# A two-layer network with edge attention and experts on one core: scores scattered through DRAM, the self-edge merge in the window, expert quarters cut into parts

## The edit

It does six things, in both layers.

- The target's score of each edge is no longer found by comparison. GpSimd scatters the scores `ad` of each of the 64 tiles into one of four DRAM tables (`spots`, `SPOTS` = 4, each row 16 bytes) at the place of the tile's first edge; SP reads the four tables back, VectorE keeps of each place the table that belongs to it (`own`, `owned`, `starts`) and spreads the score to the following edges of the same target with a scan. Zeros are written to the tables at the layer's start (`blanks`).
- Row targets are computed in a function `targets()` after each sort, with the comparison in two halves; the first stands ahead of the rounds.
- `ROUNDS1` = 0: the exchange unit, sort, targets, scatters and gathers stand ahead of all four rounds.
- Self edges alone start the running state (weight 1); clamped edges are merged in the window, with their exponential in ScalarE's looped quarters (`IN_CLAMPED`).
- Quarters are divided: `fourths` issues one matmul of `up` or two of `down`. Each exchange group has two such parts; the numbers of quarters in the other places change. The histogram takes two columns of edges in a matmul (128 weights and 256 columns instead of 128 and 64); the two useful blocks of the result are added by two transposing matmuls at the end.
- The tail's order puts stored blocks ahead of each direct pair.

```diff
-ROUNDS1 = 2
+ROUNDS1 = 0
-LOOK = 42
+SPOTS = 4
-PRE_ROUND = 11
-PRE_LATE = 14
-PRE_UNIT = 4
-IN_FRONT = 18
-IN_SCAN = 20
-IN_MERGE = 52
+PRE_ROUND = 13
+PRE_LATE = 18
+PRE_UNIT = 6
+IN_SCAN = 6
+IN_CLAMPED = 10
+IN_MERGE = 34
...
-        TAIL_ORDER = [d for i in range(DIRECT) for d in [("direct", i)] + [
-            ("stored", t) for t in range(i * STORED // DIRECT, (i + 1) * STORED // DIRECT)]]
+        TAIL_ORDER = [d for i in range(DIRECT) for d in [
+            ("stored", t) for t in range(-(-i * STORED // DIRECT), -(-(i + 1) * STORED // DIRECT))] + [("direct", i)]]
...
+            for k in range(SPOTS):
+                sp.dma_start(spots_v[k], blanks).then_inc(s_blanks, 16)
...
                 sp.wait_ge(s_next, m + 1)
                 sp.sem_inc(s_turn, 1)
+                for k in range(SPOTS):
+                    sp.wait_ge(s_put[k], m * (16 * NT // SPOTS) + 16 * NT // SPOTS)
+                    sp.sem_inc(s_turn, 1)
+                    sp.dma_start(spot[:, k, :, :].rearrange("p j h -> p (j h)"), spots_v[k]).then_inc(s_spot, 16)
                 n_more = sp.value_load(n_next[0:1, 0:1], min_val=1, max_val=MAXUNIT)
                 unit_loads(xb, n_more, 0)
...
                 pool.wait_ge(s_src, m + 1)
                 pool.sem_inc(s_pgo, 1)
+                pool.wait_ge(s_first, m + 1)
+                pool.sem_inc(s_pgo, 1)
+                for c in range(NT):
+                    k, before = c % SPOTS, c // SPOTS
+                    if before:
+                        pool.wait_ge(s_put[k], m * (16 * NT // SPOTS) + 16 * before)
+                        pool.sem_inc(s_pgo, 1)
+                    pool.indirect_dma_start(spots[k][:, :], bass.IndirectOffsetOnAxis(ap=i_row[:, 0, 1, c:c + 1].bitcast(U32), axis=0),
+                                            ad[:, c, :], None).then_inc(s_put[k], 16)
...
+            def fourths(n, begin, end, m=None):
+                for z in range(at[0], at[0] + n):
+                    k, q, part_of = begin + z // 16, z // 4 % 4, z % 4
+                    if part_of < KK and k < end:
+                        up(k, q, part_of, m)
+                    if part_of >= KK and begin < k <= end:
+                        for c in range(MB // 2):
+                            down(k - 1, q, MB // 2 * (part_of - KK) + c, m)
+                at[0] += n
...
-                for j in range(width):
-                    ins = pe.matmul(hist, one_lo[:, q % 2, j, :], one_hi[:, q % 2, j, :], start=False, stop=False,
+                for j in range(0, width, 2):
+                    ins = pe.matmul(hist, one_hi[:, q % 2, j:j + 2, :].rearrange("p a b -> p (a b)"),
+                                    one_lo[:, q % 2, j:j + 2, :].rearrange("p a b -> p (a b)"), start=False, stop=False,
                                     skip_group_check=True)
...
+                pre_part(1)
                 pe.wait_ge(xa["hit"], h + 1)
                 complete(h)
-                if h % (IDX // RANK) == IDX // RANK - 1:
-                    pre(1)
+                pre_part(1)
...
+            pe.wait_ge(s_summed, 1)
+            for k in range(2):
+                ins = pe.matmul(turned_hist, sums[:, P * k:P * k + P], ident[:, NT * k:NT * k + NT], start=(k == 0), stop=(k == 1),
+                                skip_group_check=True)
+            ins.then_inc(s_counted, 1)
+            pre_part(4 * (4 * PRE_PAIRS + 4) - at[0])
...
             with pe.Fori(0, n) as m:
                 at[0] = 0
-                experts(IN_FRONT, PRE_PAIRS, PRE_PAIRS + LOOPED, m)
...
             sort()
+            targets()
+            turn_to_next()
             rounds(ROUNDS1, ROUNDS0)
...
-                for h in range(GH):
-                    for q in range(JT // LOOK):
-                        cols = slice(LOOK * q, LOOK * q + LOOK)
-                        then(dve.tensor_tensor(prod, is_col[:, cols, :],
-                                               ad_ps[:, :, h].unsqueeze(1).to_broadcast([P, LOOK, NT]), ALU.mult))
-                        then(dve.tensor_reduce(adj[:, h, cols], prod, AX.X, ALU.add))
...
+                dve.wait_ge(s_spot, m * (16 * SPOTS) + 16 * SPOTS)
+                dve.sem_inc(s_go, 1)
+                for k in range(SPOTS):
+                    ins = dve.tensor_tensor(owned[:, k, :, :], spot[:, k, :, :], own[:, :, k].unsqueeze(2).to_broadcast([P, JT, GH]), ALU.mult)
+                then(ins)
+                then(dve.tensor_reduce(starts, owned.rearrange("p k j h -> p h j k"), AX.X, ALU.add))
+                then(dve.tensor_tensor_scan(*(a.rearrange("p h j -> p (h j)") for a in (adj[:, :, :], keeps[:, :, :], starts)), 0.0, ALU.mult, ALU.add))
```

243 lines of the change are left out of this document (139 added, 104 removed).

## The program it belongs to

```python
# layer 0: attention; then experts.  layer 1: 3x3 convolution; then experts
x = x + conv_ref(_ln_c(x), ...)
t = t + ffn_ref(_ln_t(t), ..., edge_index)
# ffn_ref: M = 8192 tokens, edge indices from 0 to 65535
src, dst = concatenate([edge_index[0], loops]), concatenate([edge_index[1], loops])
a_src, a_dst = (h * att_src).sum(-1), (h * att_dst).sum(-1)          # 4 heads
e = leaky_relu(a_src[src] + a_dst[dst], 0.2)
ee = exp(e - segment_max(e, dst)[dst])
alpha = ee / segment_sum(ee, dst)[dst]
agg = segment_sum(h[src] * alpha[:, :, None], dst) + b_gat            # 4 heads x 4 experts
scores = layernorm(agg, ln_gamma, ln_beta).mean over heads
topk_s, topk_i = top_k(scores, 2); w = softmax(topk_s)
for ei in range(4):
    g = where(topk_i == ei, w, 0).sum(-1)
    out = out + g * (gelu(x @ W1[ei] + b1[ei]) @ W2[ei] + b2[ei])     # 256 -> 512 -> 256
```

## Baseline

| what | us |
|---|---|
| median of 3 runs | 4211.4 (4206.36 to 4213.69) |
| the profiled execution, its own time | 4212.08 |
| its span | 4210.3 |
| TensorE busy (matmuls) | 3549.8 |
| TensorE weight loads busy | 2021.5 |
| VectorE busy | 3011.6 |
| ScalarE busy | 1491.1 |
| GpSimd busy | 1434.7 |
| granted TensorE clock, mean | 0.91 of full speed |

### Its profile

One profiled execution on the slowest core, in us unless ns is written; L12 is line 12 of the kernel. 1 busy time (PEld: TensorE's weight loads), 2 busy tenths in 40 slices (PEclk: granted clock), 3 DMA queues, 4 the chain that ended last, 5 costly groups with the idle time before them and its releaser, 6 DMA issues. The chain is left out here.

```text
span 4210.3 us, 51761 instructions
## 1 busy us (share of the span) xinstructions
PE 3549.8 (84%) x17914; PEld 2021.5 (48%) x17914; DVE 3011.6 (72%) x6268; ACT 1491.1 (35%) x2073; POOL 1434.7 (34%) x1016
## 2 busy tenths in 40 slices
PE   5999999999967987887799994685997878799996
PEld 2333333333325653555465652474753555565654
DVE  2676677667648887778988156867797779888257
ACT  2565555556543520122243420222530112233421
POOL 2776666667650000007730511000000006740520
PEclk9999999999986998888799997786999988899998
DMA  3000000000006300001131347126310001131247
GB/s 141 11 31 11 21 31 21 11 31 31 21 24 221 115 37 16 26 26 37 33 54 56 107 181 291 47 71 210 139 47 11 25 21 41 33 45 40 78 185 290
DMA packets 144857, 301.60 MB, mean 72 GB/s; under 512 B 20580, under 2 KB 103140, under 8 KB 139492
## 3 DMA queue, kind: packets, MB, share of 16 engines
q1 hardware_dynamic: 98212, 180.78, 12.0%
q10 hardware_dynamic: 25920, 94.38, 5.8%
q0 software_dynamic: 20480, 23.14, 3.6%
HBM read 183.42 MB, written 114.81 MB: 71 GB/s over the span
## 5 line engine op out<-in xcount | busy, mean ns | idle before, releaser
L1097 PE MATMUL l_pu<-l_tt,l_w 128*128 128x512 f32 x2048 | 1004.4, 616 | 34.7 <-ACT l_hid L1288 21.7
L1108 PE MATMUL l_pd<-l_w,l_hid 128*128 128x256 f32 x4096 | 968.8, 380 | 9.6 <-ACT l_hid L1288 9.6
L1108 PEld LDWEIGHTS l_pd<-l_w,l_hid 128*128 128x128 f32 x4096 | 782.2, 191 | 328.9 <-issue 246.8
L1288 ACT ACTIVATE l_hid<-l_pu,l_b 128x512 f32<-128x512 f32 x512 | 350.3, 687 | 1306.8 <-PE l_pu L1097 1298.1
L389 DVE TENSOR_TENSOR at_pr<-at_ps,at_decay 128x1024 f32<-128x1024 f32 x512 | 601.1, 1217 | 182.6 <-PE at_ps L503 181.5
L1042 POOL DMA_INDIRECT l_g<-hs_rows,l_i_src x336 | 391.6, 1165 | 905.1 <-DVE l_i_src L1658 803.3
L307 ACT ACTIVATE at_ab<-at_pr 128x1024 f32<-128x1024 f32 x512 | 537.1, 1055 | 436.3 <-DVE at_pr L389 400.4
L258 POOL TENSOR_TENSOR at_ab<-at_ab 128x1024 f32<-128x1024 f32 x256 | 600.9, 2372 | 180.6 <-ACT at_ab L307 180.6
L1097 PEld LDWEIGHTS l_pu<-l_tt,l_w 128*128 128x128 f32 x2048 | 400.2, 199 | 334.5 <-issue 312.8
L503 PE MATMUL at_ps<-at_qr,at_kr 32*128 32x512 f32 x2048 | 348.9, 644 | 14.5 <-issue 9.5
L522 PE MATMUL at_ps_av<-at_pr,at_v 128*32 128x512 f32 x2048 | 281.5, 612 | 7.3 <-ACT at_o L315 5.1
(11 more groups left out here) (341 smaller groups left out, 4189.0 us busy)
## 6 DMA issues: line engine op xcount, KB each, us to landing
ys<-l_yst ACTq DMA_DIRECT2D x112, 512.0 KB, 2.6
l_yb<-ys SPq DMA_DIRECT2D x28, 2048.0 KB, 9.9
l_tt<-tT ACTq DMA_DIRECT2D x36, 512.0 KB, 3.4
at_xt<-in_x SPq DMA_DIRECT2D x16, 1024.0 KB, 5.1
l_xt<-x SPq DMA_DIRECT2D x32, 512.0 KB, 4.1
tT<-l_xnT ACTq DMA_DIRECT2D x32, 512.0 KB, 4.5
l_xo<-x SPq DMA_DIRECT2D x28, 512.0 KB, 4.3
x<-at_xt SPq DMA_DIRECT2D x8, 1024.0 KB, 4.3
```

Source lines behind the costliest of these rows:

```text
L1097: ins = pe.matmul(ps_u[q % 2][:, :], w1[:, e, c, P * q:P * q + P], tt[:, s, c, :], start=(c == 0), stop=(c == KK - 1))
L1108: ins = pe.matmul(out, hid[:, k % 2, c, P * r:P * r + P], w2[:, k % GE, c, :], start=False, stop=(c == MB - 1), skip_group_check=True)
L1288: act.activation(hid[:, k % 2, q, :], ps_u[q % 2][:, :], ACT.Gelu, bias=b1[:, k % GE, q:q + 1]).then_inc(s_act, 1)
```

## Forecast, written ahead of the run

The prediction took TensorE's queue as the bound: its expert quarters plus all pauses it cannot fill. Its terms gave 2 x (-57 + 1) = -112 us against the profiled 4212.1, forecast 4100 us, range 4050 to 4160.

## Timing with the edit

New time over old: 0.9734, so faster.

The changed kernel takes 4098.9 us (median of 4 runs, 4094.64 to 4101.41), the kernel before, beside it, 4211.1 (4206.36 to 4213.69). The ratio of the two is 0.9734, with a 95% interval from 0.9718 to 0.9749. The forecast was 4100, range 4050 to 4160: right in sign and in size. From here on a kernel on another chip is compared by its ratio to the kernel before on that chip; 0.001 of ratio is 4.2 us.

A forecast was written before the change was run, and what follows sets the result against it.

The forecast's parts named there:

- Exchange: 52 groups of 2.82 us, each with half a quarter in it, TensorE full: 147 us instead of 173.6.
- rival 3: Parts do not hide between exchange groups, a group stays at 3.34 us: +27 a layer, 4154 us; chance 0.11.
- Pause of 30: A new TensorE pause of about 30 us before the first round's first chunk, while VectorE prepares candidates.
- Rounds: Four histogram rounds, chunks costed by columns: first ends at 1841, each later one takes 70 us against 61 before.
- price of 12 us for four rounds: In the histogram rounds, two-column matmuls costed by columns lose about 12 us of TensorE over the four rounds.
- rival 2: TensorE loses less: chunks cost by instruction (3 us a round), ScalarE's stops cost nothing (12): -24 a layer, 4052; chance 0.17.
- Front of the window: `s_next` at 2150 instead of 2255, the unit's list near 2157, 6 us late, and unit until 2171, 101 earlier.
- GpSimd: 64 scatters and 168 gathers start at 1785, are done at 2150, landed at 2153; needed at 2181, 28 us spare.
- Rival 5: Slower: GpSimd becomes the bound, a scatter costs 3.33 us throughout instead of 1.24: +40, 4292 us; chance 0.07.
- Looped pairs: TensorE loses about 11 us to ScalarE's stops; 68 steps take 220 + 12, loop ends at 2403 instead of 2441.
- Tail: With stored blocks ahead, none follows the last direct pair: 126 us for 145, layer's end 2553 instead of 2610.
- rival 4: Transfers bound the tail, so its order gains nothing: +19 us a layer, 4138 us; chance 0.07.

The follow-up runs named there:

- Experiment 2: Changed kernel with the exchange of before: a whole quarter behind every fourth group, the 13 others ahead of the first round's histogram; 4180.3 us, ratio 0.9922.
- experiment 4: Changed kernel with 21, 10, 10, 11 expert quarters ahead of the four histograms instead of 13 each; 4053.9 us, ratio 0.9618.
- experiment 1: Changed kernel with the histogram of before: one column per matmul, 64 wide, no turn of the sums at the end; 4092.0 us, ratio 0.9715.
- experiment 5: Changed kernel with SyncE loading the exchange unit's list ahead of the four tables instead of behind them; 4087.2 us, ratio 0.9704.
- experiment 12: Three additions for the four-table reduction, in a kernel already having quarters spread further, list first, ScalarE's stops later, 24 gathers ahead (3996.5 us); 3993.4 us, ratio 0.9483.
- experiment 7: Changed kernel with exchange unit, sort and targets behind two rounds again (`ROUNDS1` = 2), not ahead of all four; 4248.5 us, ratio 1.0087.
- experiment 8: Changed kernel with every scatter done twice, 64 more issues for GpSimd in a layer; 4191.2 us, ratio 0.9954.
- experiment 3: Changed kernel with the tail's order of before, each direct pair first and its stored blocks behind it; 4137.8 us, ratio 0.9818.

## Afterwards

### Why the prediction was right, by its steps

The stages of the first layer, us; those of the prediction are differences of its own checkpoints (1706.5, 1813.3, 2051, 2141, 2171, 2403, 2553):

| stage | forecast | measured |
|---|---|---|
| exchange, 52 groups | 147 | 149.3 |
| to the first chunk | 106.8 | 106.7 |
| to the fourth round's end | 237.7 | 231.7 |
| to the complete histogram | 90 | 89.5 |
| to the end of the unit | 30 | 33.2 |
| looped pairs | 232 | 237.0 |
| tail | 150 | 147.3 |
| sum | 993.5 | 994.7 |

The whole layers, by the loads named above, became 61.2 and 56.8 us shorter; the forecast was 56 each.

- **Exchange: right.** A group of 2.81 for 2.82, TensorE without a pause. Experiment 2 shows what the parts are worth, and puts rival 3 out.
- **Pause of 30: right** (29.19), and experiment 4 shows that it is real time: filled, it gives 24.4 a layer by the ratios.
- **Rounds: mis-sized, 6 us too long.** Cost by columns was right; what failed is the clock. The granted clock, 0.50 in the pause, was back at 1.00 from 1812.4 on and stayed there to the end of the rounds, so a chunk took 1.92 (1.83 where two follow each other). The term "8 x 3.5" of the first round, chunks at half clock, was 25.7 for 28 and makes 2.3 of the 6 us; in the three later rounds the 0.8 of a slow quarter did not come and the last chunk took 1.8 for 2.5, 68.7 a round for 70, which makes the rest. The price of 12 us for four rounds was too high as well: experiment 1 shows it is nothing, since VectorE's period covers it. So rival 2 was right that the chunks cost less; its reason, cost by instruction, is out. The rule of the Trainium skill that I set against this edit, a cycle for each moving column ("TensorE: Matmul & The Clock Gate", "Step-by-step: what each phase is for"), holds in TensorE's rows at the full clock: two wide chunks in a row, 8192 columns, take 3.66 (0.45 ns a column), and two narrow ones in experiment 1, 4096 columns, 2.03 (0.50 ns). It has no effect on the time.
- **Front of the window: mis-sized.** VectorE waited 9.99 for the list, where the forecast had some 7 from `s_next` to it. The tables' part of that was right (6 forecast, 6.5 by experiment 5: 9.99 less 3.53); what was left out is the wait for the load itself, 3.34 in the kernel before too. And the sum over the tables takes 5.02, not 2.95, which tells in the looped pairs. I took the 2.95 of the sums and products over as many elements that lie side by side; here the four terms lie far apart, and 672 sums come out for 42; that the distance is the reason was not tried by itself. The Trainium skill, "SBUF — State Buffer", section "Door 1: The DMA port swizzle (why `[64,N]` ≈ `[32,N]`)", says that memory is read in lines of 16 bytes and a jump to a new line for each element costs; the trace agrees in experiment 12, where the addition whose elements stand 16 bytes apart takes 1.40 and the two others 0.86.
- **GpSimd: right, with more room.** The last gather was issued at 2134.3, forecast 2150 (355 us behind the first scatter, for 365); 35 us were spare, not 28 (experiments 7, 8). A scatter costs 0.96 + 0.30, the gather's price. Rival 5 did not happen, and its mechanism is real: experiment 7 is slower than the kernel before by it.
- **Looped pairs: 5 us too short.** TensorE's pauses were 9.4 for 11 (so the second part of rival 2, stops that cost nothing, is out), the first exponential stands at S+18.7 for S+16 (2.1 of it the sum); but the 68 steps without the pauses took 227.6, not 221, at a granted clock of 0.97.
- **Tail: right**, 147.3 for 150, and its order is worth what was worked out (experiment 3), with rival 4 out.

So the errors of the stages were -2, +6, -3, -5 and +3 us a layer and cancelled: that 4100 is closer than its terms is luck. By the experiments that undo one part each, of the 112 us the parts in the exchange give 79 and the tail's order 35, by the ratios, and the histogram nothing that can be told. That leaves nearly nothing for the scattered scores with the earlier sort, and this remainder is no measurement: experiment 2 also fills the pause that the earlier sort makes, so the pieces are not independent, and neither the scattered scores nor the merge of the clamped edges in the window was undone alone. What experiment 7 shows is that they pay only with the sort ahead of the rounds.

### What to carry to other kernels

When a fixed stock of TensorE work is laid out between another engine's steps, the gain is the pauses filled, so list TensorE's pauses with what ended each, and check after the change that the stock was moved to where the new pauses are; here 8 of the 52 quarters moved into the first round (49 us for both layers, by the ratios), and then 3 taken out of the later ones and 5 put into a pause of 20 us (24 us), did that with two small edits. A small load that an engine is about to need belongs ahead of large ones on its queue. When a queue's spare time has been used up by such gains (35 us here), the next gain turns into a wait for it, so work the spare time out again each time.
